# Three PSUM banks in turn for the projections and turns of a vision tower, with an own order for its first two images and its last

## What was changed

Projections and turns take bank 7 and the banks psT 2 and psT 3 in turn up to step 60 and again from step 128; in between bank 7 alone. Each bank has its own pair of semaphores, and waits that bank 7 had implied are written out. In layer 0 the transposed scores keep banks 0 and 1 of psT, so that a step's scores wait for the exponential of the step before. A table MOVED gives images 0 and 1 an earlier place for their norms and projections, and images 14 and 15 other places for the second norm and the gate; the class rows' steps move too. The output bias of layer 1 is added to the rows ahead of time by a new GpSimd step (`pre`), so that the statistics of the second norm follow VectorE's sum directly. The rows of a quarter are loaded by halves, each when its own half has been stored; ScalarE's queue issues the last half.

```diff
-FIRST, LAST = -32, 8 * JOBS + 18
+BANKS_UNTIL = 8 * B - 4
+FIRST, LAST = -35, 8 * JOBS + 15
...
-    dict(stat=-31, norm=-30, tokens=-29, k=-28, sums=-28, root=-28, v=-27, scale=-27, on=-26, kturn=-25, proj=-24),
...
-         out=132, on=133, proj=134, res=135, stat3=136, norm3=137, affine3=138, gateT=143, gate=144),
+    dict(stat=-34, norm=-33, tokens=-32, k=-31, sums=-31, root=-31, v=-30, scale=-30, on=-29, kturn=-28, proj=-27),
...
+         out=132, on=134, proj=136, res=137, stat3=137, norm3=138, affine3=139, gateT=140, gate=141),
...
+MOVED = dict(stat={0: -24, 1: -22}, norm={0: -23, 1: -21}, tokens={0: -22, 1: -18}, kq0={0: -21, 1: -17},
+             kq1={0: -20, 1: -16}, cos={0: -20, 1: -13}, turn={0: -20, 1: -12}, add={0: -19, 1: -11}, sums={0: -19},
+             root={0: -19}, v={0: -19, 1: -13}, scale={0: -16}, kturn={0: -15}, qturn={0: -14}, column={0: -13},
+             gateT={14: 135, 15: 138}, gate={14: 136, 15: 139}, stat3={15: 134}, norm3={15: 135}, affine3={15: 136})
...
+def step_of(n, kind):
+
+    moved = MOVED.get(kind, {})
+    return moved[n] if n in moved else 8 * n + AT[layer_of(n)][kind]
...
+def banks_at(s):
+
+    return (0,) if BANKS_UNTIL <= s < 8 * JOBS else (0, 1, 2)
+
+
+def bank_uses():
+
+    at, last, used = {}, 0, [0, 0, 0]
+    for s in range(FIRST, LAST):
+        for kind in EARLY + LATE:
+            for n in who(s, kind):
+                free = banks_at(s)
+                last = free[(free.index(last) + 1) % len(free)] if last in free else free[0]
+                at[kind, n] = last, used[last]
+                used[last] += 1
+        if s == 8 * B - 1:
+            seam = list(used)
+    return at, seam
...
+        misc_banks = (bank7, psT[:, 2, :], psT[:, 3, :])
...
-        def load_rows(eng, q):
-
-            eng.wait_ge(x_stored[q % 2], 16 * 8 * (q // 2 + 1))
-            for n in range(2):
-                t0 = n * P + 32 * q
...
+        def load_rows(eng, q, n):
+
+            eng.wait_ge(x_stored[q % 2 * 2 + n], 16 * 4 * (q // 2 + 1))
+            t0 = n * P + 32 * q
...
-                return psT[:, h % 4, i * SEQ:i * SEQ + SEQ - i * P]
+                return psT[:, h % 2, i * SEQ:i * SEQ + SEQ - i * P]
...
-                after(pe, exps, s - 1 if layer_of(n) == 0 else s)
+                after(pe, exps, s)
+                if s == 8 * B:
+                    for bank in (1, 2):
+                        pe.wait_ge(b_done[bank], SEAM[bank])
...
-            after(pe, b7_done, USE[f"kq{j}", n])
+            ps = spot(f"kq{j}", n)
+            after(pe, *given(f"kq{j}", n))
+            pe.wait_ge(*taken("tokens", n))
...
-            dve.wait_ge(r_res, 2 * k + 1)
+            dve.wait_ge(*taken("proj", n))
...
+        def pool_bias_out(pool, n):
+
+            t = 2 * pair_of(n)
+            pool.wait_ge(normed, NORM[n] + 1)
+            settle(pool)
+            n2 = rows[:, t:t + 2, 0:C]
+            pool.tensor_tensor(n2, n2, over(lnv[:, 2 * C:3 * C], 1, 2), ALU.add).then_inc(r_pre, 1)
...
-            pool.tensor_tensor(n2, n2, over(lnv[:, 2 * C:3 * C], 1, 2), ALU.add).then_inc(r_res, 1)
-            pool.wait_ge(r_res, 2 * k + 1)
-            settle(pool)
             pool.tensor_tensor(x2, x2, n2, ALU.add).then_inc(r_res, 1)
```

More of the change, by code:

```diff
@@ L74 @@
          out0=10, out1=11, on=12, proj=13),
-    dict(statx=-22, normx=-21, stat=-21, norm=-20, affine=-19, tokens=-16, kp=-15, qp=-13, v=-12, bias=-11, column=-11,
-         qcb=-10, ck=-9, cq=-7, m3c=-6, vb=-3, kcb=-2, maxima=-2, mx=-1, ec=2,
+    dict(statx=-22, normx=-21, stat=-21, norm=-20, affine=-19, pre=-17, tokens=-16, kp=-15, qp=-13, v=-12, bias=-11,
+         column=-11, qcb=-10, ck=-9, cq=-7, m3c=-6, vb=-3, kcb=-2, maxima=-2, mx=-1, ec=2,
          out0=10, out1=11, otc=11, on=12, proj=13, res=14, stat3=15, norm3=16, affine3=17, gateT=21, gate=22),
@@ L100, in pair_of @@
     return 0 if is_class(n) else n % B + 1
+def step_of(n, kind):
+    moved = MOVED.get(kind, {})
+    return moved[n] if n in moved else 8 * n + AT[layer_of(n)][kind]
 def who(s, kind):
     found = [name for name, at in zip("ab", CLASS_AT) if at.get(kind) == s]
[L106 to L111, removed]
+    return found + [n for n in range(JOBS) if kind in AT[layer_of(n)] and step_of(n, kind) == s]
 def count(*kinds):
@@ L121, in count, with previous @@
     return at
-USE = count(*EARLY, *LATE)
-NORM, NORMX, AFFINE, CHAIN, SECOND = (count(kind) for kind in ("norm", "normx", "affine", "scale", "norm3"))
+def banks_at(s):
[12 more added lines that the diff above has]
+    return at, seam
+USE, SEAM = bank_uses()
+NORM, NORMX, AFFINE, CHAIN, SECOND = (count(kind) for kind in ("norm", "normx", "affine", "scale", "norm3"))
+PRE = count("pre")
+def previous(kind, n):
+    order = [m for s in range(FIRST, LAST) for m in who(s, kind) if not is_class(m)]
+    at = order.index(n)
+    return order[at - 1] if at else None
 RZ_OF = count("out", "out1", "out0")
@@ L396, in bass_vit_tower @@
         dve_step = sem("dve_step"); pool_step = sem("pool_step")
-        x_ps = sem("x_ps"); x_sb = sem("x_sb"); x_stored = [sem(f"x_stored{n}") for n in range(2)]; x_loaded = sem("x_loaded")
+        x_ps = sem("x_ps"); x_sb = sem("x_sb"); x_stored = [sem(f"x_stored{n}") for n in range(4)]; x_loaded = sem("x_loaded")
         z_tab = sem("z_tab")
@@ L401, in bass_vit_tower @@
         in_w = [sem(f"in_wqkv{n}") for n in range(2)]; in_wo = [sem(f"in_wout{n}") for n in range(2)]; in_vec = sem("in_vec")
-        b7_full = sem("b7_full"); b7_done = sem("b7_done")
+        b_full = [sem(f"b_full{n}") for n in range(3)]; b_done = [sem(f"b_done{n}") for n in range(3)]
         stats = sem("stats"); mvs = sem("mvs"); roots = sem("roots"); normed = sem("normed")
@@ L432, in store_lanes @@
                 eng.dma_start(x_lane[:, t0:t0 + 8, :].rearrange("m g b -> m (g b)"),
-                              xs_sb[q % 2][32 * j:32 * j + 32, n, :, :].rearrange("m g b -> m (g b)")).then_inc(x_stored[q % 2], 16)
-        def load_rows(eng, q):
-            eng.wait_ge(x_stored[q % 2], 16 * 8 * (q // 2 + 1))
-            for n in range(2):
-                t0 = n * P + 32 * q
-                for a in range(AA):
-                    eng.dma_start(rows[32 * q:32 * q + 32, 2 + n:TILES:2, C + a * AB:C + (a + 1) * AB],
-                                  x_lane[B * a:B * a + B, t0:t0 + 32, :].rearrange("c t b -> t c b")).then_inc(x_loaded, 16)
+                              xs_sb[q % 2][32 * j:32 * j + 32, n, :, :].rearrange("m g b -> m (g b)")).then_inc(x_stored[q % 2 * 2 + n], 16)
+        def load_rows(eng, q, n):
+            eng.wait_ge(x_stored[q % 2 * 2 + n], 16 * 4 * (q // 2 + 1))
+            t0 = n * P + 32 * q
+            for a in range(AA):
+                eng.dma_start(rows[32 * q:32 * q + 32, 2 + n:TILES:2, C + a * AB:C + (a + 1) * AB],
+                              x_lane[B * a:B * a + B, t0:t0 + 32, :].rearrange("c t b -> t c b")).then_inc(x_loaded, 16)
         def rows_in(eng):
@@ L451, in store_pair, with spot, given, made @@
                           rows[:, 2 * c:2 * c + 2, :]).then_inc(x_out, 16)
+        misc_banks = (bank7, psT[:, 2, :], psT[:, 3, :])
+        def spot(kind, n):
+            return misc_banks[USE[kind, n][0]]
+        def given(kind, n):
+            bank, at = USE[kind, n]
+            return b_done[bank], at
+        def made(kind, n):
+            bank, at = USE[kind, n]
+            return b_full[bank], at + 1
+        def taken(kind, n):
+            bank, at = USE[kind, n]
+            return b_done[bank], at + 1
         block = ctx.enter_context(nc.Block())
@@ L467, in _ @@
             for q in range(CH // 2):
-                load_rows(sp, q)
+                for n in range(2):
+                    load_rows(sp, q, n)
             sp.wait_ge(z_done, CH)
@@ L476, in _ @@
             sp.dma_start(wout[0][:, :, :], A["wout"][0].rearrange("(k p) f -> p k f", p=P)).then_inc(in_wo[0], 16)
-            for q in range(CH // 2, CH):
-                load_rows(sp, q)
+            for n in range(2):
+                load_rows(sp, CH - 2, n)
+            load_rows(sp, CH - 1, 0)
             sp.dma_start(wqkv[1][:, :, :], A["wqkv"][1].rearrange("(k p) f -> p k f", p=P)).then_inc(in_w[1], 16)
@@ L585, in pe_tokens @@
         def pe_tokens(pe, n):
-            after(pe, b7_done, USE["tokens", n])
+            ps = spot("tokens", n)
+            after(pe, *given("tokens", n))
             if layer_of(n) == 0:
@@ L753, in pe_turn_out @@
         def pe_turn_out(pe, n, j):
-            after(pe, b7_done, USE[f"out{j}", n])
+            ps = spot(f"out{j}", n)
+            after(pe, *given(f"out{j}", n))
             if j == 0:
@@ L758, in pe_turn_out @@
             for g in range(GROUPS):
-                mm = pe.transpose(bank7[:, g * P:(g + 1) * P], OT[:, g, 1 + j * P:1 + (j + 1) * P], ident)
-            mm.then_inc(b7_full, 1)
+                mm = pe.transpose(ps[:, g * P:(g + 1) * P], OT[:, g, 1 + j * P:1 + (j + 1) * P], ident)
```

(101 more changed lines are left out.)

219 lines of the change are left out of this document (122 added, 97 removed).

## What the kernel has to compute

```python
h = tok(...x...)                                  # K = 2 Re sum_n C B exp(log_dA * l), 8 x 256 x 256
h = concatenate([cls_tok, h], axis=1)             # 257 rows an image
# layer 0: 16 heads of 16, causal, rotary, RMS-normed queries and keys
k, q, v = split(layernorm(h) @ W_kqv.T, 3)
q, k = rms_norm(rope(q)), rms_norm(rope(k))
h = h + softmax(where(causal, -inf, q @ k.T / 4)) @ v @ W_proj.T
# layer 1: full attention on layernorm(h), then top-1 experts
x = layernorm(h)
hn = layernorm(x) * ln1_g + ln1_b
x = x + (softmax((hn @ wq + bq) @ (hn @ wk + bk).T / 4) @ (hn @ wv + bv)) @ wo + bo
hn2 = layernorm(x) * ln2_g + ln2_b
e = argmax(hn2 @ gate_w + gate_b)
h = h + x + (relu(hn2 @ w1[e] + b1[e]) @ w2[e] + b2[e])
```

## Baseline

| what | before |
|---|---|
| median of 3 runs, us | 997.32 (995.17 to 1000.65) |
| profiled execution: time, us / span, us | 998.89 / 996.9 |
| TensorE busy, us (share of the span) | 759.4 (76%) |
| VectorE / GpSimd / ScalarE busy, us | 488.6 / 359.0 / 326.0 |
| 130 to 170 us: TensorE busy of 40 us, granted clock | 25.49, 0.63 |
| 300 to 400 us (layer 0): TensorE busy of 100 us, granted clock | 82.67, 0.88 |
| 440 to 700 us (layer 1): TensorE busy of 260 us, granted clock | 230.85, 0.97 |
| 700 to 760 us: TensorE busy of 60 us, granted clock | 46.07, 0.81 |

### Its profile

The page is one execution under the profiler, slowest core; times in us unless marked ns, Lnnn a source line. Parts: engine busy times, 40 slices in busy tenths (PEclk is TensorE's granted clock), DMA queues, the critical chain, the costliest instruction groups (busy, mean ns, idle before and its releaser), DMA issues.

```text
span 996.9 us, 19000 instructions
## 1 busy us (share of the span) xinstructions
PE 759.4 (76%) x7124; PEld 550.8 (55%) x7125; DVE 488.6 (49%) x1547; ACT 326.0 (33%) x509; POOL 359.0 (36%) x469
## 2 busy tenths in 40 slices
PE   0056556788788788888898999998874199999996
PEld 0055223455455555665565666665443188888885
DVE  8993345645644656654445545435212533443432
ACT  0001221554453554443433434434320132233230
POOL 6682032544442543433233543432224102222221
PEclk9999975889798898999998999899895589999999
DMA  3017600000000000000000000000005931111110
GB/s 105 0 42 192 231 1 0 1 2 1 2 1 2 2 1 2 2 1 1 2 1 22 1 23 23 2 22 23 22 22 193 339 115 48 54 49 53 38 47 0
DMA packets 31779, 41.98 MB, mean 42 GB/s; under 512 B 14003, under 2 KB 22732, under 8 KB 31440
## 3 DMA queue, kind: packets, MB, share of 16 engines
q1 hardware_dynamic: 26544, 29.29, 9.2%
q0 software_dynamic: 3072, 8.42, 2.8%
q10 hardware_dynamic: 2080, 3.15, 1.1%
HBM read 31.90 MB, written 9.99 MB: 42 GB/s over the span
## 4 chain that ended last, share of the span: by engine, by line
PE 59%; DVE 20%; DMA 7%; issue 7%; ACT 5%; POOL 2%; DVEq 0%; POOLq 0%; ACTq 0%
PE psT L718 8%; PE psB L749 6%; PE psT L895 5%; PE psB L909 5%; DMA rows<-x_rows,idx 4%; PE psB L621 4%; PE psB L722 4%; PE psB L794 3%; PE psB L743 3%; PE psB L639 3%; PE psB L629 3%; DMA out<-rows 2%; DVE SJ L1273 2%; PE psB L674 2%; PE psB L653 2%
## 5 line engine op out<-in xcount | busy, mean ns | idle before, releaser
L718 PE MATMUL psT<-QF,KM 32*128 32x257 f32 (+2 forms) x1024 | 154.8, 392 | 14.6 <-DVE NM L1277 6.4
L722 PE MATMUL psB<-KM,QF 32*128 32x256 f32 (+2 forms) x1024 | 148.4, 410 | 4.1 <-DVE NM L1273 4.1
L1277 DVE TENSOR_REDUCE NM<-psB 128x2 f32<-128x512 f32 x128 | 82.5, 687 | 112.7 <-PE psB L722 112.7
L1273 DVE CUSTOM_DVE_ANT_0 SJ<-psB,tableb 128x129 bf16<-128x129 f32 (+1 forms) x256 | 76.5, 357 | 113.8 <-PE psB L722 113.5
L718 PEld LDWEIGHTS psT<-QF,KM 32*128 32x128 f32 x1024 | 81.7, 195 | 53.6 <-issue 31.3
L1047 ACT ACTIVATE PT<-psT 128x1028 f32<-128x1028 f32 x64 | 65.8, 1028 | 86.3 <-PE psT L729 76.6
L722 PEld LDWEIGHTS psB<-KM,QF 32*128 32x128 f32 x1024 | 87.5, 198 | 11.6 <-DVE NM L1273 6.3
L895 PE MATMUL psT<-xT,rows 128*128 128x128 f32 x768 | 93.3, 281 | 0.0
L895 PEld LDWEIGHTS psT<-xT,rows 128*128 128x128 f32 x768 | 90.2, 196 | 1.0
L1501 DVE TENSOR_SCALAR rows<-psT,b1t 128x128 f32<-128x128 f32 x192 | 54.1, 345 | 66.8 <-PE psT L895 66.8
L909 PE MATMUL psB<-w,rows 128*128 x384 | 86.7, 379 | 0.0
(11 more groups left out here) (275 smaller groups left out, 1416.1 us busy)
## 6 DMA issues: line engine op xcount, KB each, us to landing
w<-in_w SPq DMA_DIRECT2D x8, 1024.0 KB, 12.7
w1a<-in_w SPq DMA_DIRECT2D x8, 512.0 KB, 7.3
w1b<-in_w SPq DMA_DIRECT2D x8, 512.0 KB, 13.5
x_rows<-rows SPq DMA_DIRECT2D x7, 513.0 KB, 3.8
x_lane<-xs_sb ACTq DMA_DIRECT2D x32, 64.0 KB, 2.5
rows<-x_lane SPq DMA_DIRECT2D x32, 64.0 KB, 2.5
wqkv<-in_wqkv SPq DMA_DIRECT2D x2, 768.0 KB, 5.2
x_rows<-rows ACTq DMA_DIRECT2D x2, 513.0 KB, 9.4
```

Of the source, the lines that this page charges most:

```text
L718: pe.matmul(score_t_ps(n, h, i), key_of(n, h, slice(1 + i * P, 1 + (i + 1) * P)), query_of(n, h, slice(q0, T)), start=True, stop=False, sk ...
L722: mm = pe.matmul(score_ps(m, h, i), query_of(m, h, slice(1 + i * P, 1 + (i + 1) * P)), key_of(m, h, slice(0, 1 + (i + 1) * P) if layer_of( ...
L1273: e = dve.tensor_tensor_reduce(SJ[:, h % 2, j, 0:1 + (j + 1) * P], score_ps(n, h, j), tabb("mask")[:, P * (1 - j):T], 1.0, NEG, ALU.add, A ...
L1277: e = dve.tensor_reduce(NM[n % 2][:, :, c:c + 1], bank(5 + h % 2)[:, :].rearrange("p (j q) -> p j q", j=2), AX, ALU.max)
```

## A guess before measuring

The prediction took TensorE as the pacing engine in the first attention layer, idle largely from one shared PSUM bank. Layer-0 waits, score buffer, start and end summed as 997.3 - 15 + 1 - 9 - 9 = 965 us, range 950 to 983.

## Measured

The kernel now needs 2.6% less time.

| | before | after |
|---|---|---|
| median of 4 runs each, us | 996.93 (995.17 to 1000.65) | 971.17 (968.69 to 974.39) |
| ratio, 95% interval | | 0.9739 [0.9698, 0.9779] |
| profiled execution: time / span, us | 998.89 / 996.9 | 974.39 / 972.4 |
| TensorE busy, us; mean granted clock | 759.4; 0.911 | 748.7; 0.922 |

A forecast was written before the change was run, and what follows sets the result against it.

The forecast's parts named there:

- Three waits for the shared bank: First attention layer, 165 to 420 us: TensorE's waits for out1's reader 9.3, class exponential 7.9, out0's reader 5.4 us vanish.
- Of these 15 us are kept: First attention layer: of the 22.6 us freed, 15 us are gained; part turns into longer waits for hn and the maxima.
- longer waits for the normed rows (hn) and for the row maxima: First attention layer: the 13.9 us for hn stays, and part of the freed time lengthens waits for hn and maxima.
- The single score buffer costs 1 us: First attention layer: scores wait for the previous step's exponential, mostly hidden behind projections, turns or values; costs 1 us.
- the forecast's strongest rival: Layer one's 64 steps: single score buffer stalls TensorE 0.811 us each, 52 us, ending near 1016 us; slower given 0.05.
- The start gains 9 us: Before the first key turn: image 1's turn and both projections fill TensorE's 6.90 us idle gap; gain 9 us.
- The end gains 9 us: Image 15's sum to last gate sum, 23.4 us: one GpSimd residual step leaves, norm overlaps, gates stop queuing; gain 9 us.
- The rows' loads gain nothing: At the end: the rows' loads are not on the chain, so they gain nothing.
- Layer 1 keeps its time: Second attention layer: it keeps its one bank, so its waits stay; no gain counted.

## Looking back

### Why the forecast held, and which steps of it did not

The main cause of the measured outcome is the PSUM bank that all projections and turns shared. With that one bank put back (and the second score buffer with it) and everything else of the change kept, the kernel took 1004.2 us against 999.0 for the kernel before on the same chip, so that nothing of the gain was left. With the old order put back and three banks kept, the ratio to the kernel before was 0.977, close to the 0.974 of the whole change; two banks in turn gave 0.979. In the traces the one bank costs 32.1 us against the whole change, of which 11.4 are TensorE's idle time. The other 20.7 are busy time for the same matmuls at a lower granted clock, and how the bank brings that about is not shown. Nor were the banks tried alone: each kernel with more than one bank also held the bias of layer 1's output added early and the rows loaded by halves.

The forecast was 965 us, 32 us faster; the medians gave 971.2, 25.8 us faster. Point by point:

- *Three waits for the shared bank, 22.6 us in the first attention layer (layer 0), go away.* They did, all three kinds.
- *Of these 15 us are kept, less 1 us for the score buffer.* This step failed in size: layer 0 became 7.4 us shorter, and TensorE's idle time there fell from 46.1 to 40.0 us. The largest of the three waits, 9.3 us of key turns for the reader of another turn's output, was mostly not for the bank: in all five cases VectorE had ended yb, the rotated keys and queries to be turned, only 0.67 to 0.69 us before the turn began. So the bank itself held these turns for some 3.4 us in all (an estimate, five times 0.68). With three banks they wait for the data, 12.1 us for yb in place of 2.1. The forecast expected longer waits for the normed rows (hn) and for the row maxima; hn stayed (11.9 us before over the same stretch, 12.3 after), that for the maxima fell from 4.4 to 3.3, and the wait for yb grew.
- *The single score buffer costs 1 us.* In the kernel before, this edit alone left layer 0 at 247.8 us, as before, and the time at 0.998 [0.995, 1.001], far from the 52 us of the forecast's strongest rival, a stall for the exponential in every step. In the whole change TensorE does stand 9.3 us for the exponential, each time behind two table loads for a square root. With the root replaced by a copy that wait vanished, those for yb grew from 12.1 to 19.1 us, and the idle time stayed at 40.2 us. So this wait was not what the gain in layer 0 was lost to: TensorE came to the turns earlier and stood there for yb.
- *The start gains 9 us, because image 1's projections fill image 0's wait for its rotary chain, with two banks for the turns.* The stretch became 8.9 us shorter, and the wait of 6.90 us went. But the order alone does not do it. Counted from the first turn of image 0's normed rows to the first class-key scores, the kernel before took 71.6 us, the new order with one bank 70.5, three banks with the old order 65.5 and both together 59.9. So some 6 us came with the banks in the old order, which the forecast had not counted: the second half of image 0's projection no longer waits for the squares of the first, its values follow at once, and the two turns follow each other. With the banks the order gave 5.6 us more. That the sum of 9 us came out is luck in part: the two gave 11.7 us from that turn on, and the turn itself came 2.9 us later behind the token layer's end than before.
- *The end gains 9 us.* It gained 12.4. The chain that the forecast shortened, from image 15's sum to the last gate sum, went from 23.4 to 16.75 us, 6.7 of the 9 us. Both the order and the early bias, which takes a 1.27 us GpSimd step off it, were in the kernel with one bank, and there it took 17.0 us; with three banks and the old order it took 18.4. So the order is worth 1.7 us of it and the banks 0.3; the early bias alone was not tried. The other 5.7 us came ahead of that sum, where the forecast had nothing: TensorE's idle time there fell from 7.9 to 5.6 us, and the same matmuls took 26.4 us at a granted clock of 0.95, not 29.8 at 0.86; the last image's output projection alone took 1.98 us, not 3.79. With one bank they took 34.5 us at 0.71, which took back most of what the shorter chain had won.
- *The rows' loads gain nothing.* They do not help. The last one, issued on ScalarE's queue, held up the class rows' first copy to 105.5 us in the trace after, 9.7 us behind the token layer's end, where it had been 3.5. With that load on SyncE it was 3.5 again and the start was 3.8 us shorter, but the time, 0.971 [0.966, 0.977], did not tell the two apart; in the two kernels that had the load on ScalarE and one bank or the old order, the copy came 6.4 and 6.6 us behind that end and image 0's first turn at most 1.2 us later than with SyncE.
- *Layer 1 keeps its time.* 282.9 us before, 283.2 after.

What no step had: the granted clock. Of the 25.9 us won up to the routing's gather, 10.7 are TensorE's busy time for the same matmuls, and only the rest is idle time. Before and after, the clock is lowest in the two stretches in which TensorE stands for the largest share, the start (0.79 before, 0.81 after) and the end (0.67, 0.76). It does not follow the idle time in every kernel: with the load on SyncE the idle time at the end was 28.4 us and the clock 0.67. Nor does the trace tell why; differences of a few us between kernels that have the same idle time are left open for that reason.

### What to carry to other kernels

A wait for a buffer shows what came last, not what it hides: before its sum is counted as a gain, look for when the data behind that wait is ready, since TensorE here then stood for the data in its place. Where many small steps of one engine shared one PSUM bank, a second bank in turn took most of the cost here, and it could be taken from a double buffer whose second half had not set the pace. Putting one half of a change back at a time showed that the reordering, the larger part of the diff, gains little by itself: with one bank it left the time at 1.004 of before. With the banks it gained 5.6 us at the start and 1.7 in the last chain by the traces, too little for the times (0.974 with it, 0.977 without) to tell.

### What was not expected of the hardware

Equal work on TensorE varied by up to 11 us in one layer, with the granted clock: layer 0's matmuls were busy 197.5 us at 0.91 (three banks, old order) and 208.8 at 0.86 (the root replaced by a copy), at 40.2 us of idle time in both. And the token layer, which the change leaves as it was on TensorE, ended 2.4 us later in the trace after (95.8 against 93.4 us). It differs as much between traces of one and the same token layer: in the kernel before with only the score buffer made single it ended at 91.4 us. With it go TensorE's gaps put down to issue, in which it waited for nothing that the profile shows: from 20 us to the token layer's end they came to 2.0 us there, 3.9 before and 6.0 after.
